# ScalarE's extra operations of an attention batch placed elsewhere among the exponentials, and q and k projected two heads earlier

### What does this kernel compute?

```python
h = _layernorm(x, axis=-1) * (1 + ca) + sa
Q, K, V = (proj(Wq, bq), proj(Wk, bk), proj(Wv, bv))
scores = einsum('bhqd,bhkd->bhqk', Q, K) / sqrt(D_K) + rel_bias_matrix
attn = softmax(scores, axis=-1)
x = x + ga * (einsum('bhqk,bhkd->bhqd', attn, V).reshape(B, S, D) @ Wo.T + bo)
h = _layernorm(x, axis=-1) * (1 + cb) + sb
for i in range(8):                       # E = 8 experts, top 2 of the gates
    mask = any(top_idx == i)
    W1 = w1_v[i] / max(norm(w1_v[i]), EPS) * w1_g[i]     # 512 rows
    W2 = w2_v[i] / max(norm(w2_v[i]), EPS) * w2_g[i]     # 128 rows
    out += mask * (silu((h * mask) @ W1.T + b1[i]) @ W2.T + b2[i])
x = x + gb * out
```

### What does the change do?

On ScalarE the four squares of w1's rows go from behind the exponentials of steps 5 and 6 to ahead of those of steps 2 (one), 4 (two) and 6 (one). The square of w2 goes from behind the exponential of step 7 to ahead of that of step 9 (8 in the last batch). The evacuation of q and k, behind that of step 9 before, is now ahead of that of step 8. The two halves of their split come behind exponentials 9 and 11, where both stood behind 10. attn_t and gated_t change from behind steps 9 and 11 to ahead of 10 and 12, which is the same place in the order but for a half of the split. w2_hi goes from step 12 to 13. TensorE projects q and k at head 7 and not at 9. The norms that use the squares follow on GpSimd (step 13) and VectorE (14 and 15), and in the last batch the front of the experts moves by a step. No operation is added or taken away.

```diff
-                if h == 8:
+                if h == 13:
...
-                if own and h == 11:
+                if own and h == 14:
...
-                if own and h == 13:
+                if own and h == 15:
...
-                    if h == 8:
+                    if h == 9:
                         dve.wait_ge(s_sq, B * (HC + 1))
...
-                    if h == 10:
+                    if h == 11:
...
-                    if h == 12:
+                    if h == 13:
...
-            def split_hi(b):
-
-                at_least(act, s_rep_ps, QUADS * b)
-                act.wait_ge(s_qk, 2 * (b + 1))
-                for i in range(2):
-                    half_p = slice(i * P // 2, (i + 1) * P // 2)
-                    act.activation(qk_parts[half_p, i, :, :], qk[half_p, :, :], ACT.Copy).then_inc(s_hi, 1)
+            def split_hi(b, i):
+
+                if i == 0:
+                    at_least(act, s_rep_ps, QUADS * b)
+                    act.wait_ge(s_qk, 2 * (b + 1))
+                half_p = slice(i * P // 2, (i + 1) * P // 2)
+                act.activation(qk_parts[half_p, i, :, :], qk[half_p, :, :], ACT.Copy).then_inc(s_hi, 1)
...
+            def square_w1(b, k):
+
+                if k == 0:
+                    act.wait_ge(s_exp_w, 32 * (b + 1))
+                    at_least(act, s_nrm, b)
+                act.activation(squares[:, k * D:(k + 1) * D], w1_raw[:, k, :],
+                               ACT.Square, accum_out=norm_sq[:, k:k + 1]).then_inc(s_sq, 1)
+
+            def evacuate_values(b, h):
+
+                pair = b * PAIRS + (h - 4) // 8 - 1
+                act.wait_ge(s_pv, 2 * (pair + 1))
+                at_least(act, s_oT, pair)
+                act.activation(o_sb[:, :], pv_bank[:, :], ACT.Copy).then_inc(s_o, 1)
+
+            def before_exp(b, h, own, prev, nxt):
+
+                if own and h == 0:
+                    evacuate_stack(b, 1)
+                if own and h == 2:
+                    evacuate_stack(b, 2)
+                    square_w1(b, 0)
+                if own and h == 4:
+                    square_w1(b, 1)
+                    square_w1(b, 2)
+                if prev and h == 4:
+                    evacuate_values(b, h)
+                if own and h == 6:
+                    square_w1(b, 3)
+                if nxt and h == 8:
+                    evacuate_qk(b + 1)
+                if prev and h == 10:
+
+                    act.wait_ge(s_aT_ps, b)
+                    act.activation(attn_t[:, :], tail_bank[:, 0:S], ACT.Identity,
+                                   bias=cols[:, C_BV:C_BV + 1]).then_inc(s_aT, 1)
+                if prev and h == 12:
+
+                    act.wait_ge(s_y, b)
+                    act.wait_ge(s_mod, 12)
+                    row = bass.ds(b - 1, 1)
+                    act.activation(gated_t[:, :], tail_bank[:, S:2 * S], ACT.Identity, bias=ga_col[:, 1, row],
+                                   scale=ga_col[:, 0, row]).then_inc(s_yg, 1)
+                if own and h == (9 if nxt else 8):
+                    act.wait_ge(s_sq, (HC + 1) * b + HC)
+                    act.activation(squares[:, :], w2_raw[:, :], ACT.Square,
+                                   accum_out=norm_sq[:, HC:HC + 1]).then_inc(s_sq, 1)
+                if own and h == 12:
+                    evacuate_values(b, h)
+                if nxt and h == 14:
+                    evacuate_stack(b + 1, 0)
+
             def head_step(b, h, own, prev, nxt):
-                if own and h in (0, 2):
-                    evacuate_stack(b, 1 + h // 2)
-                if (prev and h == 4) or (own and h == 12):
-                    pair = b * PAIRS + (h - 4) // 8 - 1
-                    act.wait_ge(s_pv, 2 * (pair + 1))
-                    at_least(act, s_oT, pair)
-                    act.activation(o_sb[:, :], pv_bank[:, :], ACT.Copy).then_inc(s_o, 1)
+                before_exp(b, h, own, prev, nxt)
                 if (own and h >= 4) or (prev and h < 4):
                     n = b * H + h - 4
                     slot = (h - 4) % PR
@@ -917,45 +964,17 @@
                     act.activation(probs[:, slot, :, :],
                                    turned_bank[h % 2][:, :].rearrange("p (k q) -> p k q", k=QT),
                                    ACT.Exp, scale=-1.0).then_inc(s_p, 1)
-                if own and h in (5, 6):
-
-                    if h == 5:
-                        act.wait_ge(s_exp_w, 32 * (b + 1))
-                        at_least(act, s_nrm, b)
-                    for k in ((0, 1), (2, 3))[h - 5]:
-                        act.activation(squares[:, k * D:(k + 1) * D], w1_raw[:, k, :],
-                                       ACT.Square, accum_out=norm_sq[:, k:k + 1]).then_inc(s_sq, 1)
-                if own and h == 7:
-                    act.wait_ge(s_sq, (HC + 1) * b + HC)
-                    act.activation(squares[:, :], w2_raw[:, :], ACT.Square,
-                                   accum_out=norm_sq[:, HC:HC + 1]).then_inc(s_sq, 1)
                 if own and h == 7:
 
                     act.wait_ge(s_exp_t, 32 * (b + 1))
                     act.activation(w1_hi[:, bass.ds(b, 1), :], w1_t[:, :].unsqueeze(1), ACT.Copy).then_inc(s_w1h, 1)
-                if own and h == 12:
+                if nxt and h in (9, 11):
+                    split_hi(b + 1, (h - 9) // 2)
+                if own and h == 13:
                     act.activation(w2_hi[:, bass.ds(b, 1), :, :], w2_t[:, :, :].unsqueeze(1),
                                    ACT.Copy).then_inc(s_w2h, 1)
-                if prev and h == 9:
-
-                    act.wait_ge(s_aT_ps, b)
-                    act.activation(attn_t[:, :], tail_bank[:, 0:S], ACT.Identity,
-                                   bias=cols[:, C_BV:C_BV + 1]).then_inc(s_aT, 1)
-                if prev and h == 11:
-
-                    act.wait_ge(s_y, b)
-                    act.wait_ge(s_mod, 12)
-                    row = bass.ds(b - 1, 1)
-                    act.activation(gated_t[:, :], tail_bank[:, S:2 * S], ACT.Identity, bias=ga_col[:, 1, row],
-                                   scale=ga_col[:, 0, row]).then_inc(s_yg, 1)
-                if nxt and h == 9:
-                    evacuate_qk(b + 1)
-                if nxt and h == 10:
-                    split_hi(b + 1)
-                if nxt and h == 14:
-                    evacuate_stack(b + 1, 0)
                 if own and not nxt:
-                    if h == 11:
+                    if h == 12:
                         front_hi(0)
                 if not own and h == 3:
 
...
-                if nxt and h == 9:
+                if nxt and h == 7:
                     project_qk(b + 1)
...
-                    if h == 9:
+                    if h == 10:
                         pe.wait_ge(s_gate, 1)
```

More of the change, by code:

```diff
@@ L888, in _ @@
             evacuate_qk(0)
-            split_hi(0)
+            for i in range(2):
+                split_hi(0, i)
             evacuate_stack(0, 0)
```

### What did one profiled run look like?

One profiled execution on the slowest core, in us unless ns is written; L12 is line 12 of the kernel. 1 busy time (PEld: TensorE's weight loads), 2 busy tenths in 40 slices (PEclk: granted clock), 3 DMA queues, 4 the chain that ended last, 5 costly groups with the idle time before them and its releaser, 6 DMA issues.

```text
span 398.5 us, 9031 instructions
## 1 busy us (share of the span) xinstructions
PE 363.5 (91%) x2401; PEld 278.5 (70%) x2401; DVE 329.2 (83%) x1117; ACT 301.0 (76%) x557; POOL 196.9 (49%) x330
## 2 busy tenths in 40 slices
PE   8698889798888979899899999999999999999993
PEld 7465666576666657566668787887878878788881
DVE  4758979787897979789957889898898898888884
ACT  2356776767768676876688888997888888898883
POOL 5567888878888887878600222122122122121213
PEclk9759999999999999999999999999999999999997
DMA  8910111121111111110032000330013200320000
GB/s 241 354 57 2 54 54 53 53 53 53 26 39 41 53 53 53 53 52 3 2 127 89 0 0 3 107 108 26 0 23 114 103 0 0 109 105 28 0 0 27
DMA packets 18919, 23.07 MB, mean 58 GB/s; under 512 B 1192, under 2 KB 15536, under 8 KB 17872
## 3 DMA queue, kind: packets, MB, share of 16 engines
q1 hardware_dynamic: 18896, 22.80, 17.5%
HBM read 21.68 MB, written 1.11 MB: 57 GB/s over the span
## 4 chain that ended last, share of the span: by engine, by line
PE 50%; DVE 4%; ACT 3%; issue 2%; POOL 0%; DVEq 0%; ACTq 0%; POOLq 0%
PE bank L1229 21%; PE bank L1217 20%; PE bank L1015 5%; PE bank L1137 2%; DVE squares L609 1%; ACT probs L917 1%; PE bank L1107 1%; DVE h_lo L805 1%; PE bank L1085 1%; DVE z L682 1%; DVE h_hi_rest L800 1%; DVE band L830 0%; ACT z L978 0%; ACT L962 0%; ACT squares L926 0%
## 5 line engine op out<-in xcount | busy, mean ns | idle before, releaser
L460 POOL TENSOR_SCALAR w<-z,z_max 128x256 f32<-128x256 f32 x256 | 133.7, 535 | 41.2 <-issue 29.7
L682 DVE CUSTOM_DVE_ANT_0 z<-bank,band 128x256 f32<-128x256 f32 x256 | 95.7, 418 | 26.9 <-issue 20.4
L978 ACT ACTIVATE z<-bank,cols,w_scale 128x512 f32<-128x512 f32 x128 | 99.5, 778 | 23.3 <-PE bank L1217 22.8
L917 ACT ACTIVATE probs<-bank 128x512 f32<-128x512 f32 x128 | 72.8, 595 | 39.3 <-PE bank L1015 38.2
L498 POOL TENSOR_TENSOR band<-band 128x512 f32<-128x512 f32 x24 | 32.8, 1365 | 108.5 <-DVE band L830 108.5
L1015 PE MATMUL bank<-ident,w 128*128 128x128 f32 x512 | 73.7, 287 | 0.6 <-ACT probs L917 0.6
L1015 PEld LDWEIGHTS bank<-ident,w 128*128 128x128 f32 x512 | 56.8, 144 | 19.7 <-issue 14.3
L805 DVE TENSOR_TENSOR h_lo<-z,qk_parts 128x512 fp32r<-128x512 f32 x64 | 43.7, 691 | 19.2 <-ACT qk_parts L985 18.2
L805 DVE TENSOR_TENSOR h_lo<-z,h_hi_rest 128x512 fp32r<-128x512 f32 x64 | 55.9, 907 | 2.1 <-ACT h_hi_rest L985 1.3
L1137 PE MATMUL bank<-probs,v_wide 128*32 128x256 f32 x512 | 35.1, 392 | 18.3 <-ACT probs L917 9.5
L1217 PE MATMUL bank<-stack,w_hi 128*128 128x512 f32 (+1 forms) x128 | 51.7, 404 | 0.1
(11 more groups left out here) (136 smaller groups left out, 606.3 us busy)
## 6 DMA issues: line engine op xcount, KB each, us to landing
probs<-mask_rows SPq DMA_DIRECT2D x8, 1024.0 KB, 4.6
w_raw<-in_w_v_dram SPq DMA_DIRECT2D x16, 256.0 KB, 2.9
band<-in_rel_ext_dram SPq DMA_DIRECT2D x4, 768.0 KB, 8.4
w_t<-in_w_in_hid_dram SPq DMA_DIRECT2D x8, 256.0 KB, 2.7
w_t<-in_w_hid_out_dram SPq DMA_DIRECT2D x8, 256.0 KB, 3.1
x_sb<-in_x_dram SPq DMA_DIRECT2D x1, 896.0 KB, 6.9
out_dram<-x_sb SPq DMA_DIRECT2D x3, 256.0 KB, 2.3
wmod_sb<-in_wmod_dram SPq DMA_DIRECT2D x1, 384.0 KB, 3.5
```

The costliest lines, as they stand in the source:

```text
L460: sub = pool.tensor_scalar(w[:, h % WR, qt, :], z[:, h % ZR, qt, :], -1.0, z_max[:, h % ZR, qt:qt + 1], ALU.mult, ALU.add)
L682: last = dve.tensor_tensor_reduce(z[:, h % ZR, qt, :], score_bank[h % SB][:, qt * S:(qt + 1) * S], band[:, h, last_key:last_key + S][:, :: ...
L917: act.activation(probs[:, slot, :, :], turned_bank[h % 2][:, :].rearrange("p (k q) -> p k q", k=QT), ACT.Exp, scale=-1.0).then_inc(s_p, 1)
L978: act.activation(hidden[:, t % HR, :], bank[t % 2][:, :], ACT.Silu, bias=cols[:, C_B1 + t:C_B1 + t + 1], scale=w_scale[:, e, t % HC:t % HC ...
```

### How fast was the old version?

| | before |
|---|---|
| time, median of three runs | 402.23 us |
| the profiled execution's own time | 400.28 us |
| its span | 398.5 us |
| TensorE busy | 363.5 us (91%) |
| VectorE busy | 329.2 us (83%) |
| ScalarE busy | 301.0 us (76%) |
| GpSimd busy | 196.9 us (49%) |
| a steady batch of attention, 45.5 to 68.4 us: length | 22.9 us |
| in it TensorE, VectorE, ScalarE, GpSimd busy | 20.0, 19.1, 16.8, 18.7 us |
| granted clock of TensorE in that batch | 1.00 |

### Faster or slower?

New time over old: 1.0298, so slower.

The changed kernel takes 414.82 us (median of four runs, 411.74 to 415.26) where the kernel before takes 402.08 us. The ratio is 1.0298, with a 95% interval of 1.0246 to 1.0350: slower by about 12 us, where 6.3 us less had been predicted.

What follows compares the result with a forecast made beforehand. TensorE was taken as nearest its limit, idling twice a batch ahead of products with values; 0.9 us saved in each of seven batches, 6.3 us, took 402.2 to 395.9 us, range 392.8 to 400.3 us.

Steps and rivals of the forecast that it cites:

- TensorE stands nearest to its limit and idles twice a batch ahead of a product with the values: Steady batch of 22.9 us: TensorE idles 1.19 us until VectorE's division, 1.17 us until the last exponential of four.
- the projection of q and k fits into the first stop and that stop keeps its end: In TensorE's 1.19 us wait for VectorE's division: the 1.03 us projection runs inside it, and the wait's end stays.
- the last exponential ahead of the second product (exponential 11) comes 0.9 us earlier, and the product with it: ScalarE ahead of TensorE's second wait: 0.83 + 0.15 + 0.64 - 0.62 = 1.0 us, 0.9 taken for w2's readout; TensorE can follow.
- these 0.9 us carry on to the end, times seven batches: Whole kernel: seven batches times 0.9 us give 6.3 us, from 402.2 to 395.9 us.
- the operations of the norms need no term: Experts' norms on GpSimd and VectorE: the prediction does not mention them and gives them no size.
- The strongest way to the other side: w2's square ahead of exponential 9, split behind, later scores starving VectorE: each batch 0.3 us net longer, about 404.3 us; slower 0.09.
- The clock was a term put at nothing: TensorE's clock: the prediction does not mention it and gives it no size.
- The last batch, for which the forecast had put little: End of the kernel: the last batch and the experts were to gain and lose little.

### Why was the prediction wrong?

The main cause of the measured slowdown is the square root of the experts' norms on GpSimd, moved to step 13, with its reader on VectorE moved to step 14. VectorE takes its instructions in order, so it stood 0.88 us waiting for that square root, ahead of the biased scores and maximum of the last head (head 15), and TensorE's first scores of the next batch wait for just that: a new stop of 1.87 us in every steady batch. Behind every second of these stops TensorE's clock fell as well. With the square root alone moved from step 13 to step 10 in the changed kernel, the time was 399.39 us and not 414.82 us, which is 0.9916 and not 1.0298 of the kernel before's. The square root and its readers moved late in the otherwise unchanged kernel before made it 409.98 us against 403.14 us. That is the smaller loss: there VectorE waited 0.19 us and the new stop was 0.75 us, without a fall of the clock in the steady batches; how much each other part of the change adds to it is not shown.

The forecast was 395.9 us: 0.9 us gained in each of seven batches. Its steps:

- **That TensorE stands nearest to its limit and idles twice a batch ahead of a product with the values** was right as a reading. It overlooked that the end of the batch had almost no room: in the kernel before TensorE took up the next batch's scores at 151.99 us, and the last bias was over at 151.74 us.
- **That the projection of q and k fits into the first stop and that stop keeps its end** was right. It runs from 146.93 us, the first product follows at 148.42, and this product's distance to the one ahead of it is 6.05 us, where it was 6.02.
- **That the last exponential ahead of the second product (exponential 11) comes 0.9 us earlier, and the product with it,** was right in its mechanism, and too small: the second product stands 5.37 us behind the first and not 6.66, a gain of 1.29 us.
- **That these 0.9 us carry on to the end, times seven batches**, is the step that failed. The sum stopped at the second product and took for granted that everything behind it would shift along. It doesn't: the stretch from there to the next batch's first product grew from 5.43 to 6.99 us. A faster TensorE comes to the boundary earlier, and VectorE began the bias of head 15 only 1.61 us after it was through with head 14's, with the norms between them.
- **That the operations of the norms need no term** was never said, and was taken for granted. The diff names them, and GpSimd's square root takes 1.17 us on five columns. A producer at step 13 and a reader at step 14 leave one step between them, about 1.4 us in that part of the batch (156.29 to 157.68 us); the kernel before had three.
- **The strongest way to the other side**, later scores that starve VectorE behind the square of w2, with each batch 0.3 us longer and 404.3 us in all, was the wrong one: with that square and the split left where the change put them, and only the square root at step 10, a batch took 22.20 us. That an undisturbed batch of the changed kernel was 0.3 us longer (23.24 us against 22.93) came about in another way, and the agreement is chance. The clock was a term put at nothing: it fell to its lower level behind every second stop, and those batches took 24.65 to 25.01 us and not 23.24.
- **The gain itself was there.** With the square root at step 10 and its readers at 12 and 13, all else as in the changed kernel, a steady batch takes 21.97 us, 0.96 less than before, and the kernel 397.06 us against 403.14 us. That is close to the 0.9 us a batch and the 6.3 us that were forecast, for a kernel without the late norms, and in part by luck: the first stretch gained 1.29 us, and 0.28 us of it went at the boundary (5.71 us from the second product to the next batch's first one, 5.43 before), where a stop of 0.48 us was left.

How the loss is made up can be read from one operation of VectorE that runs once a batch (w2_lo, L764). From batch 0's to batch 6's it is 144.19 us in the changed kernel and 133.31 us with the square root at step 10. Of the 10.9 us, 6 x 1.05 = 6.3 us are the longer stop, and 4.7 us the three batches in which the clock fell (25.01, 24.77 and 24.65 us, less three times 23.25). The last batch, for which the forecast had put little, adds 2.2 us (23.14 and 20.90 us); there, too, the clock fell behind the stop, and VectorE waited 0.70 us for the square root. The remaining 2.7 us between the two profiled executions lie ahead of the first of these operations (0.8 us) and behind the last (1.9 us).

That the clock falls for the stops, and not for the load, is borne out by filling the stop: seven transposes of the identity matrix in the same wait, VectorE's wait of 0.88 us left as it was, brought the steady batches to 23.2 us at a granted clock of 1.00 in the profiled execution; no trace shows the batches of the other four, which took 3.2 to 3.9 us more. The time was 408.53 us, 1.018 of the kernel before's (1.0139 to 1.0221), where the changed kernel's is 1.0298 (1.0246 to 1.0350). The Trainium skill says on its page "TensorE: Matmul & The Clock Gate", section "HAM oscillation — how this bites in real kernels", that waits for data between bursts of matmuls can take the engine back to its lower clock again and again. The trace agrees that it falls anew behind a wait: behind the stop that ends at 87.45 us the granted clock was 0.50 from 88 to 90 us, and 0.72 over 86 to 92 us. The Trainium skill's page "Perfetto Trace Analysis", section "Matmul Optimizations", asks for matmuls back to back in batches, because the engine scales its power with its use. What decides between the stops that were followed by a fall and those that weren't stays open; the two kinds took turns in the steady batches, at 1.87 us each.

### What carries over to other kernels?

Where engines run in order, a small operation's place is set by what stands behind it in the queue, and not by when its result is needed. When a change speeds up one stretch, follow the gain to the next meeting point of the engines (here the last bias of a batch) and look at each thing the diff moves ahead of it, the cheap ones too; keep a producer on another engine several steps ahead of its reader. Price an idle time on TensorE by the stop and by what the clock does behind it.

### What had not been expected

- With stops of 1.87 us (2.10 us the first, 1.96 us the last) TensorE's clock fell behind every second batch boundary, at 1.4 to 1.8 us each; with 0.81 us and 0.48 us at the same place it stayed at 1.00 in every steady batch.
- Filling 0.93 us of that stop with transposes that compute nothing made the kernel faster, 408.53 us (ratio 1.018 to the kernel before) where the changed kernel has a ratio of 1.0298.
- VectorE's operation on five columns (L745, the reader of the square root) took 0.46 us in the changed kernel and 0.17 us before, and this counts: with the stop filled, the one steady batch in which it took 0.17 us was 22.96 us long, and the others, with 0.46 us, were 23.23 to 23.39 us long. In the changed kernel it started at 158.56, when GpSimd had begun a subtraction at 158.51. The Trainium skill's page "SBUF — State Buffer", section "Who interferes with whom", says that VectorE, in its modes that take two ports, and GpSimd take turns at one shared pair of ports, and that the one that issues first holds the pair for its whole instruction. The 0.46 us would fit that, but no run here isolates it, and in the run with only the norms late the same operation took 0.17 us although it started at 156.87, behind a subtraction that GpSimd had begun at 156.84.
